# Four heads instead of two in each block of value products

## The diff under test

```diff
-        PT = sb("PT", [P, 2, DC, D])
+        PT = sb("PT", [P, HPC, DC, D])
...
-            return PT[:, :, :, :].rearrange("p a c d -> p (a c) d") if t.far else rc
+            return PT[:, 0:2, :, :].rearrange("p a c d -> p (a c) d") if t.far else rc
...
-                if h >= 2:
-
-                    after(pv_mm, ("pv", s, a, h - 2))
-                copy(flat(PT[:, h % 2, :, :]), bank[:, 2, :], turn_p_ok)
+                if h >= HPC:
+
+                    after(pv_mm, ("pv", s, a, h - HPC))
+                copy(flat(PT[:, h % HPC, :, :]), bank[:, 2, :], turn_p_ok)
...
-                if h % 2 == 0:
+                if h % HPC < HPC - 1:
                     return
 
                 after(turn_p_ok, ("turn_p", s, a, h))
+                c = h // HPC
                 for k in range(DC):
-                    for one in (h - 1, h):
-                        c, p = one // HPC, one % HPC * HD
-                        ins = e.matmul(halved(3)[p:p + HD, c, :], V[:, s, k, one * HD:one * HD + HD], PT[:, one % 2, k, :],
+                    for j in range(HPC):
+                        p, one = j * HD, c * HPC + j
+                        ins = e.matmul(halved(3)[p:p + HD, c, :], V[:, s, k, one * HD:one * HD + HD], PT[:, j, k, :],
                                        start=k == 0, stop=k == DC - 1)
                         if k == DC - 1:
                             ins.then_inc(pv_mm, 1)
...
-    nc = _bacc.Bacc("TRN2", target_bir_lowering=False, num_devices=CORES)
+    nc = _bacc.Bacc("TRN2", target_bir_lowering=False, num_devices=CORES, dynamic_dma_scratch_size=8192)
```

## What the kernel has to compute

```python
# layer 0 (layer 1 is alike, with other weights, mask and norm); b=32, s=256, H=8, HD=32
q, k, v = (nx @ w + b).reshape(b, s, H, HD).transpose(0, 2, 1, 3)     # for each of q, k, v
scores = einsum('bhqd,bhkd->bhqk', q, k) / sqrt(HD) + bias
attn = softmax(scores, axis=-1)
out = einsum('bhqk,bhkd->bhqd', attn, v).transpose(0, 2, 1, 3).reshape(b, s, d)
x1 = residual + (out @ wo + bo)
...
# layer 2: attention with one head; layer 3: aggregation by edge label and a gated unit
```

## Where the time went without the edit

| what | us |
|---|---|
| time, median of 3 runs (lowest, highest) | 474.15 (472.69, 477.92) |
| the profiled execution, span of its slowest core | 471.1 |
| spans of the 8 cores in it | 461.4 to 471.1 |
| TensorE busy | 413.0 (88%) |
| VectorE busy | 240.4 (51%) |
| ScalarE busy | 210.3 (45%) |
| GpSimd busy | 165.7 (35%) |

### One profiled run, no edit

How to read it: one execution, slowest core, us unless ns; L and a number is a source line. 1 busy time by engine, 2 the same in 40 slices (tenths; PEclk the granted TensorE clock), 3 DMA queues, 4 the chain that set the end, 5 groups by cost and what they waited for, 6 DMA issues and landing times.

```text
span 471.1 us, 7620 instructions; the slowest of 8 cores (461.4 to 471.1 us)
## 1 busy us (share of the span) xinstructions
PE 413.0 (88%) x2822; PEld 348.6 (74%) x2822; DVE 240.4 (51%) x689; ACT 210.3 (45%) x535; POOL 165.7 (35%) x196
## 2 busy tenths in 40 slices
PE   5998779978888889799998899898999897789991
PEld 5987466957677757689776798596688766689991
DVE  3642244235424364555776646633633465877464
ACT  2334544824554454304663136584574664231221
POOL 5299823210517076323426325221112010213632
PEclk8756965999779978789998999799699899999996
DMA  7600310001301020000000000000000000000000
GB/s 213 213 1 2 90 45 24 0 24 46 112 1 46 24 59 10 0 24 1 23 24 10 14 1 1 24 2 1 1 1 0 1 1 2 1 0 1 2 22 22
DMA packets 7620, 12.82 MB, mean 27 GB/s; under 512 B 800, under 2 KB 3872, under 8 KB 7456
## 3 DMA queue, kind: packets, MB, share of 16 engines
q1 hardware_dynamic: 7584, 12.34, 8.8%
HBM read 11.29 MB, written 1.05 MB: 26 GB/s over the span
## 4 chain that ended last, share of the span: by engine, by line
PE 51%; DVE 9%; ACT 8%; issue 4%; POOL 3%; POOLq 0%; DVEq 0%
PE bank L1265 9%; PE bank L1272 8%; PE bank L1267 8%; PE bank L1459 5%; PE bank L1440 5%; PE bank L1258 3%; ACT S L810 3%; PE bank L1606 3%; ACT PT L780 2%; PE bank L1259 2%; PE bank L1260 2%; PE bank L1394 2%; DVE S L1081 2%; PE bank L1578 1%; PE bank L1551 1%
## 5 line engine op out<-in xcount | busy, mean ns | idle before, releaser
L810 ACT ACTIVATE S<-S,nmax 128x256 f32<-128x256 f32 x128 | 63.8, 499 | 53.9 <-DVE nmax L1081 53.8
L1081 DVE CUSTOM_DVE_ANT_0 S<-bank,nb 128x256 f32<-128x256 f32 x128 | 48.3, 420 | 40.3 <-PE bank L1260 40.1
L611 POOL TENSOR_TENSOR rstd<-rstd,power 128x2 f32<-128x2 f32 x20 | 15.1, 753 | 144.3 <-DVE rstd L1026 144.3
L780 ACT ACTIVATE PT<-bank 128x512 f32<-128x512 f32 x66 | 38.9, 590 | 45.4 <-PE bank L1440 37.7
L1440 PE MATMUL bank<-ident,S 128*128 128x128 f32 x256 | 50.2, 327 | 10.1 <-ACT PT L780 7.7
L1440 PEld LDWEIGHTS bank<-ident,S 128*128 128x128 f32 x256 | 33.6, 164 | 27.1 <-issue 12.0
L670 POOL TENSOR_SCALAR hh<-hf 128x512 fp32r<-128x512 f32 x31 | 20.9, 676 | 91.2 <-ACT hf L830 56.4
L1459 PE MATMUL bank<-PT,V 128*32 128x256 f32 x256 | 40.7, 447 | 10.3 <-ACT PT L780 9.6
L1265 PE MATMUL bank<-tTh,WH 128*128 128x256 f32 x176 | 49.7, 311 | 0.1
L1123 DVE TENSOR_TENSOR hl<-hf,hh 128x512 fp32r<-128x512 f32 x31 | 26.3, 850 | 45.0 <-POOL hh L670 45.0
L1267 PE MATMUL bank<-tTh,WL 128*128 128x256 f32 x176 | 47.3, 298 | 0.0
(11 more groups left out here) (256 smaller groups left out, 983.5 us busy)
## 6 DMA issues: line engine op xcount, KB each, us to landing
rc<-weights SPq DMA_DIRECT2D x22, 256.0 KB, 2.7
rowv<-rows SPq DMA_DIRECT2D x1, 1280.0 KB, 10.9
xin<-x SPq DMA_DIRECT2D x4, 256.0 KB, 2.9
adjb<-adj SPq DMA_DIRECT2D x4, 256.0 KB, 3.9
out<-res_y SPq DMA_DIRECT2D x4, 256.0 KB, 2.1
S<-weights SPq DMA_DIRECT2D x3, 256.0 KB, 5.5
hf<-weights SPq DMA_DIRECT2D x1, 512.0 KB, 11.5
res_y<-weights SPq DMA_DIRECT2D x1, 512.0 KB, 12.9
```

What stands on the lines that cost most here:

```text
L780: e.activation(dst, src, ACT.Copy).then_inc(done, 1)
L810: e.activation(S[:, h % SLOTS, r, :], S[:, h % SLOTS, r, :], ACT.Exp, bias=nmax[:, h % SLOTS, r:r + 1], scale=-1.0, accum_out=rsum[:, r, h ...
L1081: e.tensor_tensor_reduce(S[:, h % SLOTS, r, :], halved(h % 2)[:, r, :], nbias[s][a][:, r, :], 1.0, 3.3e38, ALU.add, ALU.min, nmax[:, h % S ...
```

## Expected

The prediction took TensorE, 88% busy, as the engine the others wait for in the attention. Its sum was 474.15 - 11.8 - 3 + 4 = 463.4 us, with a range of 455 to 474 us.

## Measured

Change in run time: +1.4%.

The changed kernel took 479.36 us (median of 4 runs; 476.03 for the kernel before in the runs beside it). The ratio is 1.0144, with a 95% interval from 1.0094 to 1.0195: slower by 1.4%, where 2.3% faster was forecast, and outside the range. Runs disturbed on one die are left out of every ratio, mean span and mean clock given here, but not of the medians, which is why a ratio can differ a little from the quotient of two medians.

What follows compares the result with a forecast made beforehand.

Steps and rivals of the forecast that it cites:

- The four column groups run together: Value products: 16 records for four heads take what a pair's 8 took, so half of 40.7 us goes, 20.3 us.
- 11.8 us lie on the path that sets the end: Value products (line 1459): their chain share is 5% of 471.1 us, 23.6 us; half of it, 11.8 us, is saved.
- Half of the 9.6 us of waits for the copy falls away: TensorE's waits at the value products for the copy into PT: half go with half the blocks; about 3 us counted.
- 4 us are taken back: Added back for the first two heads' later start, TensorE's clock falling a little oftener, and other engines ending last in places.
- The way to the other side: Value products: only two groups run together, nothing saved, each of 16 blocks waits about 0.3 us longer; 479 us, slower 0.08.

## Review

### Why the prediction was wrong

The main cause: the products of each first pair of heads no longer stand between the waits of the attention but are held until the fourth head is ready. TensorE is then granted the low one of its two clocks for longer. With the products so held and every block issued twice, which keeps the old amount of work, the kernel took 489.05 us against 474.0, ratio 1.0319, and TensorE was busy for 422.0 us where it was busy for 404.8 before. About 3 of these 15 us are the four slots and the smaller scratch, which alone measured a ratio of 1.0064 (1.0019 to 1.0108); about 12 are the holding. The concurrency gives 8 to 10 us back, and the change ends 1.4% slower.

- *The four column groups run together, and 20.3 us of TensorE's work goes.* Right in mechanism and size: 16 records take 1.07 us where 8 took 1.06, and the value products fill 22.4 us in place of 40.7, 18.3 us less.
- *Of that, 11.8 us lie on the path that sets the end.* About right, as far as it can be told apart: with half of the products left out at their old places the kernel was 10 us faster by ratio than the same kernel with all of them (0.9843 against 1.0064, 2.2% of 474). In the changed places, a block issued twice and a block issued once differ by 9.7 us by the medians and 8.3 by the ratios.
- *Half of the 9.6 us of waits for the copy falls away, a third of it counted, 3 us.* The 3 us are a third of the 9.6; a third of the half that falls away is 1.6. The waits at the value products did halve, to 4.8 us, but idle time in all did not fall (span less TensorE's busy time is 58.1 us before and 60.4 after on the slowest core, 60.3 and 60.1 as a mean of the eight). It moved: the transposes of the exponentials wait 10.0 us for the copy where they waited 7.7, and the transposes of a normalised row wait 2.78 us in a place where they waited 1.79, since the pair of products that stood there is gone.
- *4 us are taken back by the later start, an idler TensorE and a clock that falls a little oftener.* This is the step that failed. The clock was named and priced as a remainder of these 4 us, while holding the products back cost about 12 us, most of it through the clock. The granted clock fell from 0.909 to 0.846, and span x (1 - clock), half of the time at the low level, rose from 42.5 to 72.8 us: 30.3 us more, against 22.8 us less in the rest of the span. With the old amount of work in the new places most of the rise was there already: 23.1 us (66.4 against 43.3 in the kernel before beside it). With the buffers alone the rise was 4.2 us (46.7 against 42.5).
- *Nothing for the buffers.* The sum has no term for the four slots and the smaller scratch; they cost about 3 us, and why is open.
- *The way to the other side: only two groups run together, the filler work between blocks is lost, and 479 us.* The time came out at that figure, 479.36, but that is luck: the groups do run together. Only its second half, the lost filler, is near what happened, and its price was put on waits and not on the clock.

Two things bound the explanation. Less work lowers the clock even where it is not moved (0.876 with half of the products left out), so moving the products and halving them both pull at it, and their shares do not simply add. And what shows that the clock is the means is extra work: 90 useless matmuls in the idle places of the changed kernel made it 10.7 us faster (479.36 to 468.64; 12 us by the ratios, 1.0144 and 0.9888), at a clock of 0.893. The kernel before, filled likewise, gained 1.9%, so it too was paying for its clock; filled, it is level with the changed one or ahead (0.9808 against 0.9888), and no run here shows the change as a gain.

The rows read before the change held the warning: the block of eight records took 1.86 us in one window and 1.06 in the other, so the price of the low level, a factor of nearly two on such a block, was in plain sight, as were 111 us of low clock on the slowest core (471.1 x 0.118 x 2). A saving of 20 us of TensorE's work in a kernel with fixed waits should have been set against the change in those 111 us.

The Trainium skill, "TensorE: Matmul & The Clock Gate", "HAM oscillation — how this bites in real kernels", describes a kernel that falls back to half rate at each wait between its bursts and pays for every such fall. By that, the trace agrees: where the transposes of a normalised row wait 2.78 us in place of 1.79, the work behind them runs at 0.50 on all eight cores, and the stretch up to the next transposes of the exponentials takes 9.47 us in place of 8.20. That kernel's remedy is to run the matmuls together; here the runs show the other side of it, as gathering the small products into blocks emptied the places between them.

### What to carry to other kernels

When TensorE is nearly always busy and the profile shows slices in which its clock is low, price a change by two sums: the work it removes, and the time at the low clock that it adds or removes, which can be the larger. Before moving or merging small matmuls, look at what wait each stands in front of: at the place read here a pair of products of 1.06 us stood ahead of a wait, and taking it away saved nothing, as the wait grew by 0.99 us, and the clock fell behind it on every core, where five cores of six had kept it. To test for this, put useless dense matmuls into the longest idle places; if the kernel gets faster, the clock is what it pays for.

### What the runs showed of the hardware

Matmuls with 32 columns of weights run at the same time in four column groups with no loss: 16 records in 1.07 us, 8 in 1.06. The order inside the block does not matter, 22.6 us against 22.4 for all 256 records when the four heads are issued two by two; whether the engine or the compiler sees to that was not tried. The Trainium skill, "TensorE: Matmul & The Clock Gate", "Step-by-step: what each phase is for", says that matmuls stay in program order; if the order issued is the program's, a block in which the second pair does not wait for the first is hard to square with that, and the measurement decides.

A busy TensorE is not always granted the full clock. The changed kernel, core 6, in a stretch of transposes, scores over 32 rows, a block of products and, from 388.9 us on, dense products too:

```profile
380.00:384.00 4.00, 4.00 (x18) 0.52 0.01 2
384.00:388.00 4.00, 4.00 (x29) 0.50 0.00 0
388.00:392.00 4.00, 4.00 (x20) 0.50 0.00 0
392.00:396.00 4.00, 3.31 (x16) 0.50 0.01 4
```

The same stretch of the kernel before, core 0, with its pairs of products spread over it:

```profile
380.00:384.00 4.00, 3.26 (x26) 1.00 0.01 2
384.00:388.00 4.00, 4.00 (x36) 1.00 0.00 0
388.00:392.00 4.00, 2.10 (x16) 1.00 0.00 0
392.00:396.00 4.00, 3.59 (x28) 1.00 0.03 6
```

The first is busy nearly throughout and stays at half; the second is idle for up to half of a window and keeps the full clock. Part of the difference in busy time is the clock itself, as the same work lasts longer at half, so a high busy share does not say which level was granted. What had gone ahead of the low stretch was a wait of 0.85 us, in the same kind of work. Dense products over all rows and columns ran from 388.9 to 391.8 us without ending it; they ran again from 394.2 us on, and at about 397.2 us, in the next block of products, the full clock was back.
